# A spectral layer and a convolution: the convolution's first slot is emptied, and the halo rows are split from a matmul bank

## The diff under test

The first convolution slot becomes empty and the six slots hold 0, 5, 7, 3, 5 and 21 pieces instead of 5, 5, 5, 5, 5 and 16. `halo_split` is called ahead of the third group's first bn_stats instead of inside the second group, and the add of the first finished bank is called inside the fourth group. In `halo_split` the normalised rows go to a part of matmul bank 2 instead of an SBUF tile, and both halves are made from there, with another order of the axes.

```diff
--- before.py
+++ after.py
@@ -77,7 +77,6 @@
         halo = sb("halo", [C, 2, 4 * NBLK], f32)
         erow = sb("erow", [C, 2, OUTW], f32)
         ecol = sb("ecol", [C, 2, 4 * NBLK], f32)
-        hz = sb("hz", [P, NBLK, 2], f32)
         gn = sb("gn", [P, 2, NBLK, OUTW], f16)
         prod_sum = sb("prod_sum", [32, 2, C], f32)
         junk = sb("junk", [P, 3 * C], f32)
@@ -102,6 +101,7 @@
             .rearrange("p (r f) -> p r f", r=2)
         conv_in, taps, wide = (half[:, :, :].rearrange("p a b -> p (a b)")[:, a:b] for a, b in
                                ((0, 288), (288, 576), (576, 576 + K3 * TAPW * C)))
+        halo_ps = bank[2][:, P:P + 2 * NBLK].rearrange("p (r j) -> p r j", r=2)
         edge_ps = bank[6][:, 0:2 * NBLK].rearrange("p (i j) -> p i j", i=2)
 
 
@@ -187,7 +187,7 @@
 
 
         PIECES = [(u, j) for u in range(9) for j in range(4 * u, min(4 * u + 5, NBLK))]
-        SLOTS = [5, 5, 5, 5, 5, 16]
+        SLOTS = [0, 5, 7, 3, 5, 21]
         assert sum(SLOTS) == len(PIECES) == 41
 
         BURSTS = [(a, t) for t in (1, 0) for a in range(4)]
@@ -787,13 +787,14 @@
                 dve.wait_ge(halo_in, 32 * n + 32)
                 dve.wait_ge(znorm_scalars, n + 1)
                 for d in range(4):
-                    last = nc.vector.tensor_scalar(hz[32 * d:32 * d + 32], halo[:, :, d:4 * NBLK:4].rearrange("c r j -> c j r"),
+                    last = nc.vector.tensor_scalar(halo_ps[32 * d:32 * d + 32], halo[:, :, d:4 * NBLK:4],
                                                    sc[0:C, GS:GS + 1], sc[0:C, GB:GB + 1], ALU.mult, ALU.add)
                 last.then_inc(halo_step, 1)
+                hi, lo = (gn[:, half_of, :, 0:2].rearrange("p j r -> p r j") for half_of in range(2))
                 dve.wait_ge(halo_step, 2 * n + 1)
-                nc.vector.tensor_copy(gn[:, 0, :, 0:2], hz[:, :, :]).then_inc(halo_step, 1)
+                nc.vector.tensor_copy(hi, halo_ps).then_inc(halo_step, 1)
                 dve.wait_ge(halo_step, 2 * n + 2)
-                nc.vector.tensor_tensor(gn[:, 1, :, 0:2], hz[:, :, :], gn[:, 0, :, 0:2], ALU.subtract).then_inc(halo_done, 1)
+                nc.vector.tensor_tensor(lo, halo_ps, hi, ALU.subtract).then_inc(halo_done, 1)
 
             def step(n, use, k):
                 has_prev = not isinstance(n, int) or n > 0
@@ -822,13 +823,13 @@
                 for i, q in enumerate(QS):
                     dve.wait_ge(loaded[k][q], LOADS[q] * (use + 1))
                     for c in range(8 * q, 8 * q + 8):
-                        if has_prev and i == 1 and c == 8 * q + 2:
+                        if has_prev and i == 2 and c == 8 * q:
                             halo_split(n - 1)
+                        if i == 3 and c == 8 * q + 6:
+                            conv_adds(1)
                         last = nc.vector.bn_stats(stats[:, c, :], img[k][:, :, c, :])
                     if i == 3:
                         then(last)
-                    if i >= 2:
-                        conv_adds(i - 2)
 
                 mean, var = stats[:, :, 1:5:3], stats[:, :, 2:6:3]
                 then(nc.vector.tensor_tensor(meansq[:, :, :], mean, mean, ALU.mult))
```

## What the kernel has to compute

```python
x = x + _L0_conv_ref(_gn(x), L0_conv_w_real, L0_conv_w_imag)
x = x + _L1_conv_ref(_gn(x), L1_conv_weight, L1_conv_bias, 1, 1)

# L0: x_ft = fft2(x)[:, :, :16, :16]; einsum('bimn,iomn->bomn', x_ft, weight); ifft2(...).real
# L1: fft_H = fft_W = 512; sp = ifft2(einsum(fft2(pad(x)), fft2(pad(w)))).real
#     sh = sw = (512 - 256) // 2; out = sp[:, :, sh:sh + 256, sw:sw + 256]; return out + bias
```

## The kernel as it stood

| | value |
|---|---|
| time, median of 3 runs | 1306.07 us (1305.2 to 1306.11) |
| the profiled execution | 1306.28 us, its span 1304.4 us |
| TensorE (PE) busy | 1041.9 us, 80% of the span |
| VectorE (DVE) busy | 935.5 us, 72% |
| ScalarE (ACT) busy | 560.5 us, 43% |
| GpSimd (POOL) busy | 519.9 us, 40% |
| DMA | 282.90 MB, mean 217 GB/s |
| bn_stats starts of two samples in turn | 574.77 and 649.84 us |

### Its profile

How to read it: one execution, slowest core, us unless ns; L and a number is a source line. 1 busy time by engine, 2 the same in 40 slices (tenths; PEclk the granted TensorE clock), 3 DMA queues, 4 the chain that set the end, 5 groups by cost and what they waited for, 6 DMA issues and landing times. The chain is left out here.

```text
span 1304.4 us, 29479 instructions
## 1 busy us (share of the span) xinstructions
PE 1041.9 (80%) x12298; PEld 761.3 (58%) x12298; DVE 935.5 (72%) x1992; ACT 560.5 (43%) x922; POOL 519.9 (40%) x503
## 2 busy tenths in 40 slices
PE   3418887969788896969889796988979698887966
PEld 1213764839375583928567492856749284664936
DVE  6887768596776859587785958678595977859541
ACT  1655336253634525263443526344352634435242
POOL 1006336171624517171542708144270815426172
PEclk9657999999999999999999999899999999999978
DMA  9959458494865849496684849468484957847164
GB/s 310 222 127 320 135 161 277 142 332 131 295 226 195 274 126 318 130 316 205 226 276 132 282 144 353 151 223 273 133 285 141 338 170 241 279 142 251 45 218 131
DMA packets 277316, 282.90 MB, mean 217 GB/s; under 512 B 11488, under 2 KB 276672, under 8 KB 276672
## 3 DMA queue, kind: packets, MB, share of 16 engines
q1 hardware_dynamic: 276128, 280.47, 67.1%
q0 software_dynamic: 1056, 0.54, 0.2%
HBM read 145.17 MB, written 134.75 MB: 215 GB/s over the span
## 5 line engine op out<-in xcount | busy, mean ns | idle before, releaser
L371 PE MATMUL bank<-wconv,gn 128*128 128x192 f16 (+2 forms) x5904 | 429.0, 236 | 72.8 <-DVE gn L796 72.8
L371 PEld LDWEIGHTS bank<-wconv,gn 128*128 128x128 f16 x5904 | 416.7, 102 | 79.7 <-DVE gn L796 76.8
L684 POOL TENSOR_TENSOR img<-img,half 128x512 f32<-128x512 f32 x192 | 238.0, 1271 | 310.4 <-ACT half L627 310.4
L827 DVE BATCH_NORM_STATS2 stats<-img 128x6 f32<-128x512 f32 x512 | 307.8, 676 | 0.0
L963 DVE SCALAR_TENSOR_TENSOR img<-bank,nu,img 128x512 f32<-128x512 f32 x320 | 217.3, 743 | 71.0 <-PE bank L507 71.0
L507 PE MATMUL bank<-shared,et 32*128 32x512 f32 x1024 | 170.8, 745 | 66.6 <-DVE img L963 41.2
L783 DVE SCALAR_TENSOR_TENSOR img<-bank,nu,img 128x512 f32<-128x512 f32 x144 | 97.6, 695 | 158.6 <-PE bank L371 156.6
L664 POOL TENSOR_TENSOR gn<-half,gn 128x512 f16<-128x512 f32 x144 | 149.8, 1040 | 79.4 <-ACT gn L559 79.4
L627 ACT ACTIVATE half<-bank,nu 128x512 f32<-128x512 f32 x192 | 124.9, 685 | 117.0 <-PE bank L507 115.9
L657 POOL COPY pk<-img 128x512 f32<-128x512 f32 (+1 forms) x112 | 109.0, 973 | 116.8 <-PE bank L387 116.8
L507 PEld LDWEIGHTS bank<-shared,et 32*128 32x128 f32 x1024 | 54.2, 217 | 163.6 <-DVE img L963 97.4
(11 more groups left out here) (122 smaller groups left out, 973.3 us busy)
## 6 DMA issues: line engine op xcount, KB each, us to landing
img<-in_x_dram SPq DMA_DIRECT2D x128, 1024.0 KB, 8.4
out_dram<-img SPq DMA_DIRECT2D x124, 1024.0 KB, 10.3
img<-in_L_conv_w_real_dram SPq DMA_DIRECT2D x4, 1024.0 KB, 26.8
img<-in_L_conv_w_imag_dram SPq DMA_DIRECT2D x4, 1024.0 KB, 31.4
out_dram<-img SPq DMA_DIRECT2D x4, 520.0 KB, 5.8
out_dram<-img SPq DMA_DIRECT2D x4, 504.0 KB, 7.0
gn<-in_L_conv_w_real_dram SPq DMA_DIRECT2D x1, 1024.0 KB, 4.8
gn<-in_L_conv_w_imag_dram SPq DMA_DIRECT2D x1, 1024.0 KB, 7.5
```

The source lines that it names most:

```text
L371: last = nc.tensor.matmul(conv_ps(u)[:, at:at + (hi - lo) * C], gn[:, gh, j, 2 - a:2 - a + P], wconv[:, wh, a, lo * C:hi * C], start=(j == ...
L684: nc.gpsimd.tensor_tensor(part, part, half[:, copied % 3, :], ALU.add).then_inc(x1_pool, 1)
L827: last = nc.vector.bn_stats(stats[:, c, :], img[k][:, :, c, :])
```

## Timing with the edit

Run time went down by 5.4%.

The kernel after took 1236.05 us, the median of four runs (1234.44 to 1237.07), beside 1306.09 us for the kernel before (1305.2 to 1306.95): a ratio of 0.9463, with a 95% interval of 0.9446 to 0.9479. It is 70 us faster. Times in this document are medians of all runs of a kernel, while the ratios leave out runs more than 1.5% above its fastest one, which touches only the two kernels with the bank tile, the early place and the old slots.

What follows compares the result with a forecast made beforehand. VectorE and TensorE were taken to hold each other back around the halo split. A gain of 7.5 less 2.9 us, 4.6 us a sample 15 times, gave 1237 us; some 7 us for late loads made 1244 us, range 1226 to 1264.

Steps and rivals of the forecast that it cites:

- The small subtraction waits for GpSimd, and the bank operand frees it: In the halo split: VectorE's 66-element instruction took 5.12 us, ending with GpSimd's run; reading a bank, it should take 0.23 us.
- a split that is still held: Slower case: despite the bank operand the split waits for a GpSimd gap; 1350 us, with 0.06 chance of ending slower.
- The subtraction will take 0.23 us: In the halo split: reading a bank operand, the last instruction takes its minimum of 0.23 us.
- the sum: Per sample, 7.5 us gained less 2.9 us added gives 4.6 us, 15 times, 69 us, so 1237 us.
- The statistics matmul comes 7.5 us earlier a sample: Before the statistics matmul: earlier moments and no 4.6 us TensorE wait end its preceding work near 597.5 instead of 605.2.
- Five more pieces in the last slot cost 2.9 us, fully on the path: Last slot: grows from 16 to 21 pieces, adding 2.9 us a sample, as ScalarE and VectorE wait for its end.
- Three pieces behind the statistics matmul only leave idle time, as VectorE's chain ends later than they: Behind the statistics matmul: the three pieces left finish before VectorE's 6.4 us chain, so only idle time remains.
- Seven us allowed for late loads: Image loads: wanted about 7 us earlier, some may land late; some 7 us allowed for this.

## Looking back

### Why the prediction was right

The prediction added up the main terms to 1237 us, forecast 1244 us, and the kernel took 1236.05 us. A sample of it runs through four stretches, which start at its first bn_stats, the statistics matmul, the first matmul of the mixing and the way back; each mean below is over 14 samples of a trace.

- **The small subtraction waits for GpSimd, and the bank operand frees it: right, and this is the main cause.** With only the tile's definition moved from SBUF to the bank, the kernel took 1234.89 us, beside 1307.56 us for the kernel before, all of the change's gain; the subtraction, up to 5.2 us before, took 0.23 us in every sample. With the tile left in SBUF but GpSimd's subtraction cut to four of every 128 columns from the second sample on, the median of the small subtraction fell from 3.262 to 0.228 us, and it was held for long only in the first sample. With place, slots and order of the change but the tile in SBUF, the kernel took 1354.09 us: a neighbour of the subtraction was held instead, up to 7.38 us. The prediction had priced a split that is still held at 1350 us.
- **The subtraction will take 0.23 us: a size off.** It took 0.45 us, and the copy ahead of it 0.46 instead of 0.22, because the new order of axes was left out of the sum. With the bank tile in the old order both took 0.23 us. That is 0.5 us a sample at most.
- **The statistics matmul comes 7.5 us earlier a sample: right.** It came 22.97 us after the sample's first bn_stats in the mean, instead of 30.48, 7.5 us earlier. In one sample of each trace VectorE had the moments after 22.87 us (22.8 forecast), against 27.98 before, where the prediction had read 27.7. In the same two samples 4.6 us of the gain is TensorE's wait, and the pieces ahead of the matmul took 7.3 us instead of 10.8: there are 12 instead of 15, and the first 45 matmuls took 3.15 us instead of 4.50, as they no longer ran behind an idle stretch at the low clock (0.68 there, 1.00 now). Some 0.8 us of this was lost again among the column transforms.
- **Five more pieces in the last slot cost 2.9 us, fully on the path: right.** The slot took 12.41 us instead of 9.42, 3.0 us more, and the way back began right behind it; the stretch from the mixing to the way back grew by 3.05 us in the mean.
- **Three pieces behind the statistics matmul only leave idle time, as VectorE's chain ends later than they: wrong in this step, by 0.5 us a sample.** At the rate of the kernel before (five pieces in 3.16 us) three would take 1.9 us. In the sample compared they took 3.75 us, at a granted clock of 0.54, and ended at 579.07 us, behind VectorE's chain (578.18 us). In the mean the stretch from the statistics matmul to the mixing took 7.39 us instead of 6.88. The way back gave as much again, 20.29 us in the mean instead of 20.85. In most samples the two go together: in the two in which the mixing began after 6.74 us the way back took 20.86 us, at a clock of 0.91 and 0.92, and in the three in which it began after 8.1 to 8.3 us the way back took 19.9 us, at 1.00. The sum priced neither. So its 4.6 us a sample, against 75.35 - 70.84 = 4.5 measured, owes something to two effects of the clock that cancel. The sum took this 15 times. The 69 us between the two traces are 14 times 4.5 us and some 6 us more: the first interval between two statistics matmuls shrank by 8.4 us, and the end of the launch, behind the last one, grew by 2.6 us.
- **Seven us allowed for late loads: not needed.** TensorE waited for the picture's loads 3.8 us once, against 2.8 us once before. This allowance is the distance between the 1244 us forecast and the 1237 us of the sum.
- **What the prediction did not see: place and slots bring next to nothing by themselves.** With the bank tile and the new order of axes, both of them moved the time from 1247.79 us to 1236.05 us, inside the uncertainty of the ratios (0.9415 to 0.9583 against 0.9446 to 0.9479), and each without the other loses: the late place alone made it 1324.04 us, the new slots alone 1265.23 us. They are one decision. Emptying the first slot allows the split to come after the halo transfer has landed, which spares VectorE 19.5 us of waiting, and pays for it with 3.0 us a sample in the last slot.

What stays open: the kernels with the bank tile, the early place and the old slots spread by 1.8% and 2.1% from run to run (1232.27 to 1254.86 and 1215.89 to 1241.12 us), while the kernel after spreads by 0.2%. In a trace of the first, the samples took 68.5 to 73.8 us each, while those of the kernel after took 69.6 to 71.4 us. Most of the difference lies ahead of the statistics matmul, which came 24.7 to 29.2 us after the first bn_stats in the one and 22.9 to 23.1 us in the other. There VectorE's wait for the halo transfer ran from nothing to 3.0 us a sample, and in two samples the clock was 0.94 instead of 1.00, with 24.8 and 24.9 us of TensorE's busy time instead of 23.2. This is within one trace; that the same sets the spread from run to run is not shown.

### What to carry to other kernels

A tiny instruction can hold two engines when VectorE has to wait for GpSimd: look in the per-line view for an instruction whose maximum is many times its minimum, and in the timeline for whose run ends when it ends. Give it an operand in a matmul bank, where a bank has room; here that cost nothing (0.23 us from either memory in the old order of axes). After reordering its axes look again at its neighbours, as the hold can stand at another instruction of the same chain. When work is shifted between slots of a fixed order, shift the instruction that releases it as well, and test the parts separately: here the slots and the place each lost time alone, and together only kept what the tile had gained.

### What the runs showed of the hardware

- The hold does not end with one instruction of the other engine. In the kernel before, VectorE's subtraction started at 582.58 and ended at 587.70, inside which GpSimd ran several copies and subtractions of 1.03 to 1.12 us back to back; the run ended at 587.62. In all 15 samples in which the subtraction was held, it ended 0.08 to 0.10 us behind the end of GpSimd's run. In the kernel with the SBUF tile in the new order the first normalisation was held up to 7.38 us in the same way.
- Which instruction of the chain is held changed with the order of axes; place and slots differed too, so the order's part is not isolated. With the tile in SBUF, old order: the normalisation free (0.385 us), the subtraction held (median 3.262 us). New order: the normalisation held (up to 7.38 us), the subtraction, which then ran behind GpSimd's run, 0.446 us.
- A fast stretch can be followed by a low clock without a pause. In the kernel after, TensorE was busy for 3.80 of 3.80 us from 571.5 to 575.3, at a clock of 1.00, and then got 0.54 for the next 3.7 us. In the kernel before, the same stretch behind the statistics matmul kept 1.00 (605 to 612 us). The rows show the fall; no run here isolates its cause.
